# Reordering TensorE's instructions in a relative-position attention: bias groups, projection and transposes

**Profile.** How to read it: one execution, slowest core, us unless ns; L and a number is a source line. 1 busy time by engine, 2 the same in 40 slices (tenths; PEclk the granted TensorE clock), 3 DMA queues, 4 the chain that set the end, 5 groups by cost and what they waited for, 6 DMA issues and landing times.

```text
span 872.8 us, 26099 instructions
## 1 busy us (share of the span) xinstructions
PE 808.3 (93%) x10422; PEld 556.3 (64%) x10422; DVE 583.3 (67%) x1609; ACT 375.0 (43%) x727; POOL 267.5 (31%) x265
## 2 busy tenths in 40 slices
PE   4789899999989888999999999988999899999996
PEld 3577456666655535555565565555557699899886
DVE  8597786666688896878988887876565423333315
ACT  3573122222246415355365464546754444444430
POOL 2580000000095521011211211305677254444540
PEclk9797999999989965969999989798999999999999
DMA  7700231327303972242433423312231467777738
GB/s 209 307 7 1 71 124 61 139 96 237 105 1 88 312 209 59 59 99 53 109 64 91 111 54 95 66 30 80 58 95 53 152 204 225 214 220 220 222 111 272
DMA packets 107696, 108.68 MB, mean 125 GB/s; under 512 B 48620, under 2 KB 93500, under 8 KB 106652
## 3 DMA queue, kind: packets, MB, share of 16 engines
q1 hardware_dynamic: 103052, 97.92, 38.4%
q0 software_dynamic: 4544, 9.35, 3.1%
HBM read 82.25 MB, written 44.78 MB: 146 GB/s over the span
## 4 chain that ended last, share of the span: by engine, by line
PE 67%; DVE 10%; DMA 7%; ACT 5%; issue 4%; SPq 3%; POOL 3%; POOLq 0%; DVEq 0%; ACTq 0%
PE bank L2240 7%; PE bank L2250 7%; PE bank L2009 6%; PE bank L1843 5%; PE bank L1832 5%; PE bank L1844 5%; PE bank L1900 5%; PE bank L1981 4%; PE bank L1926 3%; ACT sb_arena L984 3%; PE bank L1949 3%; PE bank L2170 2%; DMA expert_results<-sb_arena 2%; PE bank L1985 2%; PE bank L2160 2%
## 5 line engine op out<-in xcount | busy, mean ns | idle before, releaser
L1429 DVE TRANSPOSE_TENSOR_REDUCE sb_arena<-bank 128x16 f32<-128x512 f32 x192 | 120.4, 686 | 16.9 <-PE bank L1949 16.7
L984 ACT ACTIVATE sb_arena<-bank 128x512 f32<-128x512 f32 x192 | 99.3, 606 | 45.7 <-PE bank L1949 45.7
L1075 ACT ACTIVATE sb_arena<-bank,sb_arena 128x256 f32<-128x256 f32 x156 | 65.3, 471 | 91.3 <-PE bank L2240 90.5
L813 POOL DMA_INDIRECT expert_results<-sb_arena x78 | 74.7, 958 | 89.2 <-DVE sb_arena L1696 76.6
L908 ACT ACTIVATE sb_arena<-bank 128x512 f32<-128x512 f32 x64 | 38.2, 597 | 139.2 <-PE bank L1844 139.2
L1832 PEld LDWEIGHTS bank<-sb_arena 128*128 128x128 f32 x512 | 67.0, 193 | 40.6 <-issue 27.9
L2240 PE MATMUL bank<-sb_arena 128*128 128x256 f32 x312 | 75.9, 386 | 2.5 <-DVE sb_arena L1692 2.3
L1832 PE MATMUL bank<-sb_arena 128*128 128x128 f32 x512 | 69.5, 279 | 9.0 <-DVE sb_arena L1255 9.0
L2250 PE MATMUL bank<-sb_arena 128*128 128x128 f32 x624 | 75.9, 275 | 0.0
L1255 DVE TENSOR_TENSOR sb_arena<-sb_arena,bank 128x512 f32<-128x512 f32 x64 | 43.7, 684 | 46.9 <-ACT sb_arena L908 46.8
L2250 PEld LDWEIGHTS bank<-sb_arena 128*128 128x128 f32 x624 | 72.7, 192 | 0.1
(11 more groups left out here) (261 smaller groups left out, 1380.8 us busy)
## 6 DMA issues: line engine op xcount, KB each, us to landing
sb_arena<-in_w SPq DMA_DIRECT2D x39, 578.0 KB, 4.0
dispatched_rows<-in_padding SPq DMA_DIRECT2D x8, 2064.0 KB, 9.6
sb_arena<-dispatched_rows SPq DMA_DIRECT2D x39, 129.0 KB, 2.2
sb_arena<-q_parts SPq DMA_DIRECT2D x8, 512.0 KB, 5.3
sb_arena<-k_parts SPq DMA_DIRECT2D x8, 512.0 KB, 6.6
context_rel<-sb_arena SPq DMA_DIRECT2D x256, 8.0 KB
sb_arena<-expert_results SPq DMA_DIRECT2D x16, 256.0 KB, 6.2
q_parts<-sb_arena SPq DMA_DIRECT2D x24, 128.0 KB, 3.1
```

The costliest lines, as they stand in the source:

```text
L813: nc.gpsimd.indirect_dma_start(yD[:, :], bass.IndirectOffsetOnAxis(ap=rid[:, k, r:r + 1], axis=0), YS[:, k, r, :], None).then_inc(s_yo[k], 16)
L984: nc.scalar.activation(dst, src, ACT.Exp).then_inc(s_ex, 1)
L1075: nc.scalar.activation(HMT[:, k % 2, b, :], bank[2 * (k % 2) + b // 2][:, b % 2 * GT:(b % 2 + 1) * GT], ACT.Silu, bias=W1[:, k, 2 * I1 + b ...
L1429: v.tensor_reduce(dst.rearrange("p h b -> p (h b)"), ring(i, 1, r)[:, :].rearrange("p (b c) -> p b c", c=32), AX, ALU.max, apply_transpose ...
```

**Starting point.**

| | us |
|---|---|
| median of 3 runs | 875.11 (874.21 to 876.93) |
| the profiled execution | 874.62, span 872.8 |
| TensorE (PE) busy | 808.3, 93% of the span |
| VectorE (DVE) busy | 583.3, 67% |
| ScalarE (ACT) busy | 375.0, 43% |
| granted TensorE clock, mean | 0.922 of full speed |

**Task.**

```python
scores = jnp.einsum('bhqd,bhkd->bhqk', q, k)
rel_idx = jnp.clip(pos[None, :] - pos[:, None], -MAX_REL_POS, MAX_REL_POS) + MAX_REL_POS
rel = rel_emb[rel_idx]
scores = scores + jnp.einsum('bhqd,qkd->bhqk', q, rel)
causal = jnp.tril(jnp.ones((L, L), dtype=bool))
scores = jnp.where(causal[None, None], scores, NEG_INF)
attn = jax.nn.softmax(scores, axis=-1)
ctx = jnp.einsum('bhqk,bhkd->bhqd', attn, v)
ctx = ctx + jnp.einsum('bhqk,qkd->bhqd', attn, rel)
out = ctx.transpose(0, 2, 1, 3).reshape(B, L, MODEL_DIM) @ w_o.T
```

**Patch.** The first group of relative scores of the next step moves from the start of round two into round one, ahead of the last part of the weighted relative terms. The third group moves ahead of the projection, and the sixth ahead of the fifth part's scores of round two. The first transpose of the maxima moves behind the weighted relative terms of its part. In the last step, the calls of the next stage (`last_round`) come ahead of the projection.

```diff
--- before.py
+++ after.py
@@ -2093,27 +2093,27 @@
                 relative = ((), (), (0, 1), (2, 3), (4, 5), (6, 7))
                 for part in range(6):
                     scores(i, 1, k, part)
-                    if part == 3:
-                        transpose_maxima(i, 0)
+                    if part == 5 and not last:
+                        relative_scores(i + 1, 1 - k, 0)
                     if not first:
                         if values[part]:
                             weighted_values(i - 1, values[part])
                         if relative[part]:
                             weighted_relative(i - 1, relative[part])
-                for part, banks in enumerate(((0, 1), (2,), (3,), (4,), (5, 6), (7,))):
-                    if part == 0 and not last:
-                        relative_scores(i + 1, 1 - k, 0)
+                    if part == 3:
+                        transpose_maxima(i, 0)
+                for part, banks in enumerate(((1,), (2,), (3,), (4, 5), (6,), (7,))):
                     scores(i, 2, k, part)
                     if part == 0:
                         transpose_maxima(i, 1)
+                    if last:
+                        last_round(part)
+                    if not last:
+                        for g in banks:
+                            relative_scores(i + 1, 1 - k, g)
                     if part == 1 and i >= 2:
                         pe.wait_ge(s_nm, 2 * i + 2)
                         project(i - 2)
-                    if last:
-                        last_round(part)
-                    if not last:
-                        for g in banks[part == 0:]:
-                            relative_scores(i + 1, 1 - k, g)
 
             third_transposes(0)
             third_transposes(1)
```

**Forecast.** TensorE, busy nearly without a gap, was taken to set the attention's pace, VectorE and ScalarE close behind in places. 2.3 less 1.5, plus about 0.7, gave 1.5 us faster: 873.6 us, range 871.0 to 877.0.

**Effect.** The kernel now needs 0.69% more time.

| | kernel before | changed kernel |
|---|---|---|
| median | 875.30 us | 882.19 us |
| runs, lowest to highest | 19, 870.75 to 878.56 | 19, 874.92 to 888.94 |
| ratio, 95% interval | | 1.0069 (1.0044 to 1.0095) |
| profiled execution, its span | 874.62, 872.8 | 885.28, 883.5 |
| TensorE busy in it | 808.3 | 815.2 |

A forecast was written before the change was run, and what follows sets the result against it.

The forecast's parts named there:

- The transpose's wait would go: First transpose of the maxima: TensorE's 0.53 us wait on VectorE's join goes; such waits sum to 2.3 us in four places.
- The first group in round one would wait: First relative group, after the sixth part's scores: TensorE waits 0.2 to 0.3 us in six middle steps, 1.2 to 1.8 in all.
- the double group only comes a part earlier, so the sum stays: Round two: TensorE's waits on ScalarE's exponentials, 0.38 us at a time, are not removed; as many groups lie between parts.
- VectorE would save a late bias once or twice: VectorE gets its bias groups a little sooner, which may save about 1 us; the sum took about 0.7.
- The strongest way to a slower kernel: Copy wait nearer 0.6 us each step, VectorE giving nothing back in round one: 878 us; slower by over 0.3% had chance 0.16.

**Why the prediction was wrong: a stretch at the lower clock moved to where TensorE sets the pace.**

The prediction was 873.6 us, within 0.3% of the time before; measured was a ratio of 1.0069 (1.0044 to 1.0095), slower by 0.7%.

**The main cause** is the granted clock of TensorE. In each step of the attention the clock falls to its 1.2 GHz level for about 3.5 us or more. In the kernel before, that stretch mostly lies in round two, where ScalarE's exponentials set the pace and TensorE has time to spare; with the sixth relative group moved ahead of the fifth part's scores it starts later and lies on the weighted values at the start of round one, where TensorE sets the pace. There 3.5 us at half the clock hold the work of half that time: groups of weighted values that took 0.62 us took 1.04 to 1.08, and the first four of them 3.99 us in place of 2.72. Over the seven steps between the first and the last second transpose of the maxima, the lower clock in round one grew from 11.3 to 27.3 us, and the first four groups of weighted values from 24.3 to 32.1 us, 7.7 more. Round two, which the stretch left, took 2.7 us less up to the first weighted values (105.9 and 103.1), and everything else 0.6 more (112.2 and 112.7). The sum, 5.6 us, is what the seven steps grew by. Of the lower clock as a whole there was less than before in them, 50.8 us against 58.9: where it lies made the loss, not how much of it there is. With the sixth group alone put back, the kernel took 0.9996 (0.9967 to 1.0026) of the time before, although all the rest of the change was still in it.

The Trainium skill, "TensorE: Matmul & The Clock Gate", Part 1, "What's actually happening", says that this clock has a half and a full level, and that it is activity which releases it from the lower one. The traces agree on the levels: windows of half a microsecond have a granted clock of 0.50 inside a low stretch and 1.00 outside it. That activity is what releases it no run here shows by itself.

Step by step:

- *The transpose's wait would go, 2.3 us at most.* Right: the 0.53 to 0.64 us in four steps are gone. With both groups put back, and the later transpose left as changed, steps with no lower clock in round one and 3.4 us of it in round two took 33.4 us, against 33.7 to 34.0 before.
- *The first group in round one would wait 0.2 to 0.3 us a step on ScalarE's copy, 1.2 to 1.8 us in all.* The wait was nearly right: 0.31 us in six steps, 1.9 us in all. What it costs is somewhat more: the stretches from the first four groups of weighted values to the second transpose, seven together, got longer by 2.2 us when this part alone was added to the kernel before, and shorter by 3.1 when it alone was undone in the changed kernel. Undone there, the kernel still took 1.0034 (1.0008 to 1.0061) of the time before.
- *In round two the double group only comes a part earlier, so the sum stays.* This is the step that failed. In a step whose only low stretch is one of 3.5 us round two did about keep its length (14.74 us before, 14.58 after), but the argument counted gaps and took each matmul's duration as fixed; the place of the double group (the fifth and sixth relative groups together) is what moved the low stretch onto the weighted values. That cost 7.7 us there and gave 2.7 us back in round two. The kernel before had rows at both levels, weighted values of 1.04 us at 383 us and of 0.62 at 418, and a mean granted clock of 0.922; the prediction didn't ask what the order would do to it.
- *VectorE would save a late bias once or twice, about 1 us (the sum counted 0.7).* Not seen: in the same step the stretch from the first four groups of weighted values to the relative terms of round one's fourth part shrank by 0.74 us, and the moved transpose alone, with its wait of 0.55 and its own 0.26 us, makes 0.81.
- *The strongest way to a slower kernel.* It was named as a longer wait on the copy, 0.6 us a step; the wait was 0.31. The loss came from another place; a rival about the clock was missing.

**What stays open.** That the sixth group's place moves the low stretch is shown by one trace each of four kernels with it against four without. Why it does is not shown. A kernel that ran the seventh group twice, 0.95 us more of the same small matmuls right behind the fifth part's scores, kept the low stretch out of round one in only two of seven steps, in the trace of its slowest execution. Its timed ratio of 1.0027 (0.9988 to 1.0066) doesn't tell. Also, the sixth group alone on the kernel before was timed at 1.0017 (0.9982 to 1.0052): its slow weighted values are in the trace, its loss in the time is within the noise. The costs of the two moved groups also do not simply add: in one trace of each the seven steps took 240.6 us with both put back, 241.1 with the first alone moved, 243.0 with the sixth alone moved and 247.9 with both, and in the time, too, only the kernel with both has its whole interval above 1.004. Why the pair costs more than its parts is open; of the 4.9 us that the first group adds to the sixth, 1.7 are in the slow weighted values. Of the 10.7 us between the two profiled spans, 5.5 lie behind the attention, in a part that varied by 5 us among traces without relation to the order.

**What to carry to other kernels.**

Where TensorE alternates between small matmuls paced by another engine and large ones that it paces itself, read the granted clock by stretch, in windows of half a microsecond, and ask in which of the two its low stretches fall: in the first they cost little here (0.03 us for each microsecond by a fit over 40 steps of eight traces), in the second about half of their length (0.51 us for each). A reorder that keeps every gap and every instruction can still shift such a stretch from one to the other, so its forecast needs a rival for the clock. Compare the same instruction's duration before and after (here 0.62 and 1.04 us) ahead of counting waits. The mean granted clock doesn't tell: it was 0.922 in the profiled execution before and 0.926 in the slower one after.

**What the runs showed of the hardware that was not expected.**

The wait that the change removed was itself made by GpSimd. VectorE's join of the maxima (L1436) takes 0.23 us by itself, but 1.12 to 1.23 us where an addition of GpSimd was under way; it then ended 0.1 us after GpSimd's. The kernel before, timelines of GpSimd and VectorE in one step:

```profile
460.22 1.27 POOL L774 TENSOR_TENSOR sb_arena<-sb_arena 128x512 f32<-128x512 f32 x1 [7.45 <-DMA sb_arena<-context_rel]
```

```profile
460.36 1.21 DVE L1436 TENSOR_TENSOR sb_arena<-sb_arena 128x64 f32<-128x64 f32 x1
```

The Trainium skill, "SBUF — State Buffer", "SBUF: two separate sides", says that VectorE and GpSimd share one pair of ports under an exclusive lock, held for a whole instruction, so that the later one is blocked; among others this holds for a VectorE instruction with two inputs in SBUF, as the join is, against one of GpSimd that reads SBUF. The trace agrees: the join started 0.14 us after the addition and ended at 461.57, the addition at 461.49. With both groups put back, a join that began 0.60 us before the end of the addition took 0.69 us. In the two later steps of the kernel before whose join took 0.23 us (at 531.01 and 566.41) the transpose did not wait at all. How the two engines meet shifts with every change of order: in the changed kernel's trace only the first of these joins after 390 us took 1.28 us, the others 0.23.

The other surprise is that in the changed kernel's trace the clock fell at 489.5 us while TensorE was busy: 3.60 of the 3.80 us ahead of the low stretch were busy, at full clock, with scores, biases and relative groups of 32 rows. It came back to full while the weighted values, in f32 on 128 rows, were running.
